# Embedding of the next batch inside the attention of this one, in one unrolled order of steps

### Which function is being tuned?

```python
h = einsum('bhid,oi,od->bho', x, weighted_sum, weight)     # x: 4 x 512 x 256 x 4
# attention on layernorm(h), 16 heads of 16
qkv = layernorm(h) @ W_qkv + b_qkv
scores = q @ k.T / 4 + slopes[head] * minimum(s - t, 0)
h = h + (softmax(scores) @ v) @ W_proj + b_proj
# experts on layernorm(h): top 2 of 8, softmax of the two logits as gates
topv, topi = top_k(layernorm(h) @ Wr + br, 2)
# each expert takes its first 512 tokens, in token order
out[e] = gelu(xg[e] @ W1[e] + b1[e]) @ W2[e] + b2[e]       # 256 -> 1024 -> 256
h = h + sum over a token's experts of gate * out
```

### What does the change do?

All loops over batches go. One table (`timeline`) gives, for a batch, the step at which each piece of work runs, from -45 to 50 relative to the batch's first score step, and every engine walks through the pieces of all batches in that one order; a batch's table starts 32 steps after the one before. Within a step the order is: early ScalarE work, the pair of maxima, the other products (a group of values, or a piece of the embedding, or the router), the scores, and late VectorE, GpSimd and DMA work. A batch's maxima now run 13 steps ahead of its scores. The maxima use two PSUM banks and the scores two; the embedding of batches 1 to 3 has one bank for transposed inputs and one for products. The normalisations move from VectorE and ScalarE to GpSimd, the copy of the embedding from VectorE to ScalarE, and the store of q and k to SyncE's queue. The buffers of transposed inputs are single instead of double, and several constants are loaded into the space of `probs`.

```diff
-LEAD = 26
-MIDDLE = 16
+QK = (0, 2, 1, 3)
...
+def timeline():
+    act_first, maxima, products, scores, second = {}, {}, {}, {}, {}
+    def put(slot, at, what, n=0):
+        slot.setdefault(at, []).append((what, n))
+    for n in range(2 * NT):
+        put(products, 2 * n - 45, "turn_x", n)
+        put(act_first, 2 * n - 44, "x_high", n)
+        put(second, 2 * n - 44, "x_low", n)
+        put(products, 2 * n - 42, "embed", n)
+    for t in range(NT):
+        put(act_first, 4 * t - 39, "h_copy", t)
+        put(second, 4 * t - 39, "stats", t)
+        put(second, 4 * t - 38, "normal", t)
+    for n in range(2):
+        put(products, 2 * n - 26, "turn_ln", n)
+        put(second if n == 0 else act_first, 2 * n - 25, "ln_high", n)
+        put(second, n - 24, "ln_low", n)
+        put(products, 2 * n - 14, "value", n)
+        put(second, 2 * n - 13, "value_out", n)
+    for j in range(4):
+        put(products, 2 * j - 22, "qk", j)
+        put(act_first, 2 * j - 21, "qk_out", j)
+        put(second, 2 * j - 21, "qk_low", j)
+        put(second, 2 * j - 20, "store", j)
+    for g, (load, copy) in enumerate(((-17, -10), (-9, -9), (-6, -3), (1, 5))):
+        put(second, load, "load", g)
+        put(second, copy, "copy_v", g)
+        put(products, 8 * g - 5, "rows", g)
+        put(act_first, 8 * g - 4, "rows_out", g)
+        put(second, 8 * g - 4, "rows_low", g)
+        put(second, 8 * g + 12, "heads_out", g)
+        put(products, 8 * g + 13, "heads", g)
+        put(second, 8 * g + 14, "y", g)
+    for p in range(NA // 2):
+        put(maxima, p - 13, "max", p)
+    for u in range(NU):
+        put(scores, u, "scores", u)
+    for n in range(4 * NG):
+        put(products, 2 * n + 5, "values", n)
+    for at, what, n in ((38, "turn_y", 0), (38, "turn_y", 1), (40, "project", 0), (41, "project", 1),
+                        (45, "turn_rows", 0), (46, "turn_rows", 1), (47, "route", 0), (49, "rank", 0)):
+        put(products, at, what, n)
+    for at, what, n in ((39, "y_out", 0), (39, "y_out", 1), (46, "rows_copy", 0), (47, "rows_copy", 1),
+                        (50, "gap", 0)):
+        put(act_first, at, what, n)
+    for at, what, n in ((41, "sum", 0), (42, "sum", 1), (42, "moments", 0), (43, "moments", 1), (43, "norm", 0),
+                        (44, "norm", 1), (48, "logits", 0), (49, "choose", 0), (50, "gates", 0), (50, "place", 0)):
+        put(second, at, what, n)
+    return act_first, maxima, products, scores, second
+ORDER = {what: i for i, what in enumerate((
+    "max", "scores", "rows", "heads", "turn_y", "values", "turn_x", "embed", "turn_ln", "qk", "value", "turn_rows",
+    "project", "route", "rank", "x_high", "x_low", "h_copy", "rows_out", "rows_low", "y_out", "rows_copy", "gap",
+    "qk_out", "heads_out", "ln_high", "ln_low", "y", "value_out", "stats", "normal", "sum", "moments", "norm",
+    "logits", "choose", "gates", "place", "qk_low", "copy_v", "store", "load"))}
+def all_steps():
     steps = []
...
-            steps.append((what, int(n), int(batch == "new")))
+    slots = timeline()
+    for at in range(-45, NU * (NB - 1) + 51):
+        for slot in slots:
+            found = [(what, n, b) for b in range(NB) for what, n in slot.get(at - NU * b, ())]
...
-        psS = bank[0:3]
...
-            bank_x, bank_e, bank_q, bank_l, bank_v = bank[0:2], bank[2:4], bank[4:6], bank[6], bank[7]
...
-        psO, psP, psM = bank[3], bank[4:7], bank[7]
...
+        psS, psP, psO, psM, psX, psY = bank[0:2], bank[2:4], bank[4], bank[5], bank[6], bank[7]
+        def x_bank(b, n):
+            return psM if b == 0 and n % 2 else psX
+        def y_bank(b, n):
+            return psO if b == 0 and n % 2 else psY
+        def spare(b):
...
-            body(attention_begin())
-            with engine.Fori(0, NB - 1) as b:
-                body(attention_round(b))
-            body(attention_end())
...
+                    elif what == "embed":
+                        t, half = n // 2, n % 2
+                        if (b, n) == (0, 0):
+                            pe.wait_ge(wtok_ready, 1)
+                        if half == 0:
+                            pe.wait_ge(h_copied.sem, h_copied.at(b, t - spare(b)))
+                            if t == 0:
+                                pe.wait_ge(v_done.sem, v_done.at(b, -1))
+                        pe.wait_ge(xt_done.sem, xt_done.at(b, n))
+                        for k in range(4 * half, 4 * half + 4):
+                            last = split_product(
+                                pe, y_bank(b, t)[:, 0:C], [xT[i][:, k, :] for i in range(2)],
+                                [wtok[i][:, k // CH, k % CH, :] for i in range(2)],
+                                start=(k == 0), stop=(k == XD * CH - 1))
+                        last.then_inc(em_full.sem, 1)
...
+                    elif what == "max":
+                        g, t, pair = n // 8, n % 8 // 2, n % 2
+                        if n % 8 == 0:
+                            pe.wait_ge(stack_loaded[g].sem, stack_loaded[g].at(b, 0))
+                        if (b, n) == (0, 0):
+                            pe.wait_ge(rows_placed, 4 * 16)
+                            pe.wait_ge(wtok_ready, 1)
+                        pe.wait_ge(s_done.sem, s_done.at(b, 2 * n - 1))
+                        for side in range(2):
+                            deep = slice(side * SIDE, side * SIDE + MROW)
+                            pe.matmul(psS[side][:, :], q_stack[deep, g, pair, t * P:(t + 1) * P],
+                                      k_stack[deep, g, pair, :], start=True, stop=True).then_inc(s_full.sem, 1)
...
+                                half = slice(side * SIDE, (side + 1) * SIDE)
+                                if turn == 0:
+                                    pe.wait_ge(p_done.sem, p_done.at(b, 2 * n + side - 2))
+                                pe.matmul(psP[side][:, s * P:(s + 1) * P], ident_fold[half, turn, :],
+                                          rel_fold[half, turn, :], start=(turn == 0), stop=(turn == 1))
+                        for side in range(2):
+                            deep = slice(side * SIDE, side * SIDE + DEPTH)
+                            pe.matmul(psP[side][:, :], k_stack[deep, g, pair, s * P:(s + 1) * P],
+                                      q_stack[deep, g, pair, :], start=False, stop=True,
+                                      skip_group_check=True).then_inc(p_full.sem, 1)
...
+                    elif what == "h_copy":
+                        act.wait_ge(em_full.sem, em_full.at(b, 2 * n + 1))
+                        act.wait_ge(residual_ready.sem, residual_ready.at(b, n - NT))
+                        act.activation(h_in[:, n, :], y_bank(b, n)[:, 0:C], ACT.Copy).then_inc(h_copied.sem, 1)
...
+                    elif what == "max":
+                        g, t, pair = n // 8, n % 8 // 2, n % 2
+                        if n % 8 == 0:
+                            dve.wait_ge(rows_turned.sem, rows_turned.at(b, g - 2))
+                        for side in range(2):
+                            tile, first = 2 * n + side, T - P - t * P
+                            dve.wait_ge(s_full.sem, s_full.at(b, tile))
+                            dve.wait_ge(s_done.sem, s_done.at(b, tile - 2))
+                            dve.tensor_tensor_reduce(
+                                masked[side][:, :], psS[side][:, :], rel[:, first:first + T], 1.0, LOWEST, ALU.add,
+                                ALU.max, top_score[g % 2][:, t, 2 * pair + side:2 * pair + side + 1]
+                            ).then_inc(s_done.sem, 1)
...
+                for what, n, b in steps:
+                    if what == "normal":
+                        pool.wait_ge(moments_in_ready.sem, moments_in_ready.at(b, n))
+                        pool.tensor_scalar(var_in[:, n:n + 1], moments_in[:, n, 1:2], EPS, None,
+                                           ALU.add).then_inc(var_in_ready.sem, 1)
+                        pool.wait_ge(var_in_ready.sem, var_in_ready.at(b, n))
+                        pool.tensor_tensor(rstd_in[:, n:n + 1], var_in[:, n:n + 1], power[:, :],
+                                           ALU.pow).then_inc(rstd_in_ready.sem, 1)
+                        pool.wait_ge(rstd_in_ready.sem, rstd_in_ready.at(b, n))
+                        pool.wait_ge(lt_full.sem, lt_full.at(b, n // 2 - 2))
+                        if (b, n) == (0, 0):
+                            pool.wait_ge(wtok_ready, 1)
+                        pool.tensor_scalar(ln[:, n, :], h_in[:, n, :], moments_in[:, n, 0:1], rstd_in[:, n:n + 1],
+                                           ALU.subtract, ALU.mult).then_inc(ln_ready.sem, 1)
+                        pool.tensor_tensor(residual[:, b * NT + n, :], h_in[:, n, :], bp_all[:, :],
+                                           ALU.add).then_inc(residual_ready.sem, 1)
...
```

(143 more changed lines are left out.)

1119 lines of the change are left out of this document (433 added, 686 removed).

### What does the profiler show before the change?

The page is one execution under the profiler, slowest core; times in us unless marked ns, Lnnn a source line. Parts: engine busy times, 40 slices in busy tenths (PEclk is TensorE's granted clock), DMA queues, the critical chain, the costliest instruction groups (busy, mean ns, idle before and its releaser), DMA issues. The chain is left out here.

```text
span 685.6 us, 13012 instructions
## 1 busy us (share of the span) xinstructions
PE 562.4 (82%) x3869; PEld 389.6 (57%) x3869; DVE 405.1 (59%) x1140; ACT 315.2 (46%) x564; POOL 177.9 (26%) x200
## 2 busy tenths in 40 slices
PE   1989998769878889797778877631999999999992
PEld 1989987423323443243333433320899898989982
DVE  5555455666758667666757661320477677677731
ACT  2143442335757546556557637310443544444350
POOL 0263533210110115011500222452020331233033
PEclk9999999856989968999899989955999999999997
DMA  8766557430131112311231000043343654472222
GB/s 264 192 212 210 205 184 241 149 122 1 49 94 49 33 48 90 89 40 44 77 93 47 31 10 24 31 133 113 107 140 85 160 153 141 90 175 34 54 32 31
DMA packets 49138, 69.83 MB, mean 102 GB/s; under 512 B 7608, under 2 KB 32915, under 8 KB 49104
## 3 DMA queue, kind: packets, MB, share of 16 engines
q1 hardware_dynamic: 38064, 53.13, 25.5%
q0 software_dynamic: 6288, 7.77, 6.4%
q10 hardware_dynamic: 4752, 8.52, 3.4%
HBM read 46.10 MB, written 23.72 MB: 102 GB/s over the span
## 5 line engine op out<-in xcount | busy, mean ns | idle before, releaser
L289 DVE CUSTOM_DVE_ANT_0 masked<-bank,rel 128x512 bf16<-128x512 f32 x256 | 167.0, 688 | 77.5 <-PE bank L280 70.1
L958 ACT ACTIVATE probs<-bank 128x512 f32<-128x512 f32 x256 | 138.7, 594 | 106.5 <-PE bank L866 105.3
L280 PE MATMUL bank<-stacks 54*128 54x512 f32 x256 | 72.0, 559 | 42.2 <-DVE top_score L289 33.6
L1437 POOL DMA_INDIRECT out_dram<-given,taken x32 | 50.5, 1579 | 161.9 <-DVE given L1383 154.6
L280 PEld LDWEIGHTS bank<-stacks 54*128 54x128 f32 x256 | 26.5, 203 | 110.9 <-DVE top_score L289 79.3
L1330 ACT ACTIVATE act_raw<-bank,b1T 128x512 f32<-128x512 f32 x64 | 43.7, 688 | 78.4 <-PE bank L181 56.6
L1370 DVE TENSOR_TENSOR hidden<-act_raw,hidden 128x512 fp32r<-128x512 f32 x64 | 44.1, 691 | 59.0 <-ACT hidden L1338 59.0
L879 PE MATMUL bank<-probs,v_aug 128*32 128x512 f32 x512 | 75.8, 669 | 0.1
L866 PE MATMUL bank<-stacks 56*128 56x512 f32 x256 | 69.0, 530 | 0.0
L1142 POOL TENSOR_TENSOR m_rows<-m_raw,m_rows 4x512 fp32r<-4x512 f32 x16 | 20.2, 1265 | 141.6 <-ACT m_raw L949 141.6
L862 PE MATMUL bank<-rel_fold,ident_fold 64*128 64x128 bf16 x512 | 42.8, 241 | 4.1 <-ACT probs L958 3.1
(11 more groups left out here) (166 smaller groups left out, 1206.6 us busy)
## 6 DMA issues: line engine op xcount, KB each, us to landing
stacks<-parts SPq DMA_DIRECT2D x192, 64.0 KB, 2.1
x_tiles_in<-in_x_dram SPq DMA_DIRECT2D x16, 512.0 KB, 5.4
parts<-qk_part ACTq DMA_DIRECT2D x32, 256.0 KB, 2.3
w_raw_even<-in_L_ffn_W_dram SPq DMA_DIRECT2D x6, 1024.0 KB, 7.4
x_tiles_in<-in_L_ffn_W_dram SPq DMA_DIRECT2D x5, 1024.0 KB, 4.9
h_and_ln<-in_L_ffn_W_dram SPq DMA_DIRECT2D x5, 1024.0 KB, 7.4
slots<-empty SPq DMA_DIRECT2D x8, 520.0 KB, 6.5
taken<-slots SPq DMA_DIRECT2D x8, 520.0 KB, 3.7
```

The lines of the kernel that those rows point to most:

```text
L280: pe.matmul(psS[(k + side) % 3][:, :], q_stack[deep, g, pair, t * P:(t + 1) * P], k_stack[deep, g, pair, :], start=True, stop=True).then_i ...
L289: dve.tensor_tensor_reduce(masked[k % 3][:, :], psS[k % 3][:, :], rel[:, first:first + T], 1.0, LOWEST, ALU.add, ALU.max, top_score[g % 2] ...
L958: act.activation(probs[n // GH % 2][:, hd, n % 2, :], psP[(2 * k + i) % 3][:, :], ACT.Exp, scale=slope[g * GH + hd]).then_inc(p_done.sem, 1)
L1437: pool.indirect_dma_start(out=out[:, :], out_offset=bass.IndirectOffsetOnAxis(ap=taken[i][:, s, TOKEN:TOKEN + 1].bitcast(U32), axis=0), in ...
```

### How long did it take before?

| | us |
|---|---|
| median of 3 runs | 684.63 |
| lowest to highest | 683.32 to 690.75 |
| the profiled execution | 687.42 |
| its span in the trace | 685.6 |
| TensorE (PE) busy | 562.4 (82%) |
| VectorE (DVE) busy | 405.1 (59%) |
| ScalarE (ACT) busy | 315.2 (46%) |
| GpSimd (POOL) busy | 177.9 (26%) |

### What was expected?

TensorE was taken to bound both merged stages. Scores 60 us earlier less 49 us of longer steps gave 11 us, a higher clock another 6 us: 668 us forecast, range 642 to 702.

### What happened to the run time?

New time over old: 1.080, so slower.

The changed kernel takes 742.45 us (median of 4 runs, 738.01 to 745.99) against 687.69 us for the kernel before beside it: 1.080 times as long, 95% interval 1.070 to 1.090.

A forecast was written before the change was run, and what follows sets the result against it.

The forecast's parts named there:

- The scores start earlier: Start of the attention: with only batch 0's embedding ahead, first scores at about 88 us, 60 us earlier.
- Three embeddings add 78 us of TensorE, 0.5 us a step: Attention steps: three embeddings at 26 us of TensorE each, a quarter in the leading steps, the rest over 128 steps.
- TensorE then needs 2.4 to 2.5 us a step, and with part of its waits left a step takes 2.6 us: The 128 attention steps: with the embeddings added they take 333 us instead of some 284 us.
- The router's tail and the experts keep their lengths: After the attention steps: the router's tail and the experts take as long as before, no change.
- Fuller steps raise the clock, worth 6 us: Attention steps: the granted clock, 0.91 before, rises a little with fuller steps, saving another 6 us.
- The way to the slower side, two PSUM banks in place of three, 705 us: Attention steps: waits for maxima and exponentials make 2.9 us a step, kernel about 705 us; slower by over 1%: 0.21.

The follow-up runs named there:

- run 7: Not a label: words of "a run 7 us above its median", the profiled run (654.26 us, median 646.94) of the changed kernel without three embeddings and three routers.

### Why was the prediction wrong?

It forecast 668 us, faster; the kernel takes 742 us, 1.080 times as long as before. The scores start 52 us earlier, but the 128 score steps take 386.7 us instead of 283.9, 103 us longer. The main cause is not the embedding put into the attention, but the one fixed order of steps made for it, with its two PSUM banks in place of three and its moved pieces: with three of the four embeddings left out the steps still took 362.0 us, so 78 of the 103 us are lost without them. The dearest pieces in that order are the routers, which stand in line with the scores. With three of the four embeddings left out the kernel took 720.0 us; with three of the four routers left out, and all embeddings in, 680.5 us; with both left out 646.9 us.

- **The scores start earlier: right, but 8 us less than forecast.** Forecast at 88 us, measured at 96.0 us after 147.8.
- **Three embeddings add 78 us of TensorE, 0.5 us a step: too dear.** They lengthened the 128 steps by 25 us (386.7 against 362.0 us without them); with three routers left out the kernel took 34 us longer with them than without (680.5 against 646.9). The rest found room, partly because TensorE then ran at a higher clock: 0.97 in the second batch with the embedding, 0.77 without.
- **TensorE then needs 2.4 to 2.5 us a step, and with part of its waits left a step takes 2.6 us: this is the step that failed, in the waits.** A step took 3.02 us (386.7 / 128). Its waits, put at 0.1 to 0.2 us, were 0.52 us (66.4 / 128), more than the 0.36 us of the kernel before (45.8 / 128). TensorE was busy 2.50 us a step, as forecast, but by luck, as two errors cancel: without any embedding in batches 1 to 3 it was already busy 2.23 us, where the prediction took 1.97 from one stretch of the kernel before (over all its steps it was 1.86), and the embedding added 0.28 instead of 0.5. The prediction took TensorE's idle time as room to be filled, and priced the new order only as its way to the slower side. The waits for VectorE's maxima did vanish (27.8 to 0.5 us), but others came: 21.7 us for the copied attention sums, 10.9 us for exponentials, and 11.6 us for what the router needs: y, the attention output from VectorE, and the normalised rows from GpSimd.
- **The router's tail and the experts keep their lengths: right** (52 and 206 us against 50 and 203). But the routers of the first three batches lie in the steps, and leaving them out took 62 us off, their own work with it. In the kernel before, a batch with a router in its steps took about 11 us longer than the first, which has none (76.5 and 75.3 against 64.9): an estimate of 33 us for three, if anything low, since the first batch ran at a lower clock (0.81 against 0.87 and 0.93).
- **Fuller steps raise the clock, worth 6 us: wrong.** Over the steps it is 0.86 after 0.89. It was 0.98 and 0.97 in the first two batches, and down to 0.69 in the last, where no embedding is left.
- **The way to the slower side, two PSUM banks in place of three, 705 us:** right in direction, and in the kernel before that alone cost 33 us (720.0 us). But in the new order a third bank for the last batch's scores changed nothing, and one for the maxima, in the kernel without three embeddings, gave 7.5 us, of which 1.3 us lay in the steps.

Without the embedding in batches 1 to 3 the steps hold as many matmuls as in the kernel before (1792 recorded in each), and take 78 us longer. TensorE was busy 284.8 us with them after 238.2, at a granted clock of 0.77 after 0.89, and idle 77.2 us after 45.8. So some 47 of the 78 us are equal work done more slowly, and 31 more waiting.

By pieces, of the 103 us the embedding is 25 to 34. About 29 is what three routers cost more than the estimate for the old order (62 - 33). The remaining 45 us or so is the new order without router and embedding: 296.0 us against an estimated 251 (283.9 - 33); the 296.0 is from a run 7 us above its median, so up to 7 us of the 45 may be that run's. Part of it shows in the first batch without embedding, which has no router in either kernel and 396 matmuls in both: it took 73.3 us after 64.9. TensorE waited in it 9.2 us for exponentials, where it had not waited for them before, and 4.2 us for the copied sums after 0.5. Part is where the products stand: with the scores put straight after the maxima again, in the full kernel, it took 721.6 us, 21 us less. How the rest divides among banks, moved pieces and clock was not separated: a third bank for the scores was tried in the last batch alone, and the pieces moved to GpSimd and ScalarE were not put back. The 52 us gained at the start could not pay for this.

How the router costs more than its own work was seen in a pair of runs without three embeddings. In the second batch's steps 6 to 15 TensorE waits in turn for VectorE's y (2.0 us), GpSimd's normalised rows (2.15 us) and ScalarE's copy of them (1.51 us), and the scores queue behind it; the exponentials stood still 5.05 us at one such place. After it the clock stayed low: steps 19 to 31 of that batch, with 166 matmuls and neither embedding nor router among them, took 36.7 us at a granted clock of 0.76, and 30.0 us at 0.94 in the run that also left the routers out. That the router's presence lowers the clock is shown by this pair; that it does so through these waits is argued. The Trainium skill, page "TensorE: Matmul & The Clock Gate", section "A second HAM failure mode: psum-queue depth-cycling", describes for another kernel a TensorE that idles briefly between groups of matmuls, swings between its two clocks and loses throughput; the pair agrees in the loss, as TensorE was busy 27.1 us with the same matmuls at 0.76 and 22.6 us at 0.94. Of its two levels (1.2 and 2.4 GHz) TensorE was at the lower far longer in the first. The low clock is carrier rather than sole cause: six needless matmuls in each of the last 42 steps raised the last batch from 0.69 to 0.85, but the kernel took 752.0 us after 742.5.

The change also gave GpSimd the normalisations. One of 128x256 took 511 ns on VectorE before and takes 1233 ns on GpSimd now (the router's 1219, after 596 on ScalarE), and TensorE waits 5.5 us for the router's in the steps. The Trainium skill, page "GPSIMD Engine Reference", section "8. Key points", puts elementwise work at about twice as fast on VectorE; the trace's 2.4 times agrees roughly.

### What carries over to other kernels?

Idle time of the bounding engine is not room until the waits that make it are known: before filling it, price the order that the filling needs, best by a run of the new order with the filling left out. In an engine that takes its work in one fixed order, a side chain (here the router) is better put behind the work that feeds the next engine: here, with the scores ahead of all such pieces, the kernel took 21 us less. Putting the chain several steps behind its inputs as well was not tried. A piece that waits ahead of the scores stops the scores and the exponentials, and the clock was lower behind it (0.76 against 0.94 without it). Two by two runs (with and without each of two pieces) tell what each costs in place, which sums of busy time do not.

### What was not expected of the hardware?

Once low, the granted clock stayed low though TensorE was mostly at work: 0.50 (its lower level, 1.2 GHz) to 0.52 over 40 us in which TensorE was busy 32 us. In the changed kernel's last batch (stretch, its length, TensorE's busy time with its count of matmuls, granted clock, share of DMA, GB/s):

```profile
420.00:430.00 10.00, 7.10 (x36) 0.52 0.01 2
430.00:440.00 10.00, 9.52 (x52) 0.50 0.00 0
440.00:450.00 10.00, 8.59 (x56) 0.50 0.02 7
450.00:460.00 10.00, 7.02 (x34) 0.50 0.14 47
```
